# Expert slots: slot 1 turned before the first product, last slot handed on in two tiles, drains on POOL

**Trace summary.** One profiled execution on the slowest core, in us unless ns is written; L12 is line 12 of the kernel. 1 busy time (PEld: TensorE's weight loads), 2 busy tenths in 40 slices (PEclk: granted clock), 3 DMA queues, 4 the chain that ended last, 5 costly groups with the idle time before them and its releaser, 6 DMA issues.

```text
span 1145.4 us, 21174 instructions
## 1 busy us (share of the span) xinstructions
PE 1002.4 (88%) x7006; PEld 922.7 (81%) x7007; DVE 691.9 (60%) x1732; ACT 566.1 (49%) x1184; POOL 490.9 (43%) x537
## 2 busy tenths in 40 slices
PE   4899997779999998589998996999998389999994
PEld 4788886779899997578986885788887389999994
DVE  4488878545455553456765676588877355555451
ACT  5567655244454452245554554667663154454450
POOL 3145443435565565741221001254544356566563
PEclk9899998679999999789999998999998699999998
DMA  4021243212211221300121114011211301121120
GB/s 148 1 75 56 75 148 126 78 48 59 77 51 55 58 80 34 97 28 29 37 75 37 38 43 142 16 59 56 88 44 65 111 29 57 57 72 55 55 74 20
DMA packets 50803, 73.13 MB, mean 64 GB/s; under 512 B 5151, under 2 KB 43425, under 8 KB 50081
## 3 DMA queue, kind: packets, MB, share of 16 engines
q1 hardware_dynamic: 42016, 45.75, 13.5%
q0 software_dynamic: 8704, 26.29, 6.1%
HBM read 41.54 MB, written 31.00 MB: 63 GB/s over the span
## 4 chain that ended last, share of the span: by engine, by line
PE 56%; DVE 10%; POOL 3%; DMA 3%; issue 3%; ACT 3%; SPq 0%; DVEq 0%; POOLq 0%; ACTq 0%
PE banks4to L393 27%; PE bank L393 20%; PE banks4to L1456 4%; DVE pT_lo L1696 1%; PE bank L1044 1%; PE bank L1468 1%; DMA slot_z<-routed_rows 1%; POOL attn_x L1778 1%; DVE out_rows L918 1%; ACT pT_hi L1588 1%; DVE zT_lo L824 1%; DVE chunk_max L1686 1%; POOL routed_rows L773 1%; PE bank L481 1%; DVE gT_lo L835 1%
## 5 line engine op out<-in xcount | busy, mean ns | idle before, releaser
L1188 DVE TENSOR_TENSOR relu_squared<-relu 128x512 f32<-128x512 f32 x136 | 157.4, 1172 | 111.3 <-ACT relu L1139 74.5
L1239 POOL TENSOR_TENSOR hr_lo<-relu_squared,hr_hi 128x512 fp32r<-128x512 f32 x136 | 186.4, 1380 | 83.6 <-DVE relu_squared L1188 80.3
L1139 ACT ACTIVATE relu<-bank,slot_k_bias 128x256 f32<-128x256 f32 x204 | 84.8, 467 | 193.2 <-PE bank L393 153.9
L393 PE MATMUL banks4to<-v_hi,hr_hi 128*128 128x256 f32 x544 | 155.4, 286 | 3.6 <-DVE slot_out L1197 2.8
L393 PE MATMUL banks4to<-v_hi,hr_lo 128*128 128x256 f32 x544 | 152.4, 280 | 0.0
L393 PE MATMUL banks4to<-v_lo,hr_hi 128*128 128x256 f32 x544 | 152.3, 280 | 0.0
L393 PE MATMUL bank<-shT_hi,k_hi 128*128 128x256 f32 x408 | 120.4, 295 | 14.8 <-DVE shT_lo L1179 8.5
L773 POOL DMA_INDIRECT routed_rows<-out_rows,row_index x64 | 65.9, 1030 | 152.1 <-DVE row_index L906 137.4
L393 PE MATMUL bank<-shT_lo,k_hi 128*128 128x256 f32 x408 | 118.4, 290 | 0.0
L393 PE MATMUL bank<-shT_hi,k_lo 128*128 128x256 f32 x408 | 118.4, 290 | 0.0
L393 PEld LDWEIGHTS banks4to<-v_hi,hr_hi 128*128 128x128 f32 x544 | 102.4, 188 | 7.4 <-issue 7.2
(11 more groups left out here) (246 smaller groups left out, 2995.1 us busy)
## 6 DMA issues: line engine op xcount, KB each, us to landing
slot_row<-routed_rows SPq DMA_DIRECT2D x34, 258.0 KB
slot_z<-routed_rows SPq DMA_DIRECT2D x34, 256.0 KB
x_rows<-in_x SPq DMA_DIRECT2D x8, 512.0 KB, 3.9
attn_x<-x_after_ffn SPq DMA_DIRECT2D x16, 256.0 KB, 2.9
attn_out<-x_after_ffn SPq DMA_DIRECT2D x16, 256.0 KB, 2.7
x_after_attention<-attn_out SPq DMA_DIRECT2D x16, 256.0 KB, 2.1
x_rows<-x_after_attention SPq DMA_DIRECT2D x8, 512.0 KB, 4.0
raw_k<-in_k_w SPq DMA_DIRECT2D x2, 1024.0 KB
```

What stands on the lines that cost most here:

```text
L393: mm = pe.matmul(outv, w(pw), m(pm), start=(n_first and k == 0), stop=(n_last and k == 2))
L1139: last = act.activation(b.r[q % 2][:, (h % 2) * SLOT:(h % 2 + 1) * SLOT], b.bank(1 + q)[:, (h % 2) * SLOT:(h % 2 + 1) * SLOT], ACT.Relu, b ...
L1188: dve.tensor_tensor(b.sq[q % 2][:, :], b.r[q % 2][:, :], b.r[q % 2][:, :], ALU.mult).then_inc(f["sq"], 1)
L1239: pool.tensor_tensor(b.hr[p][1][:, 2 * q:2 * q + 2].rearrange("p h n -> p (h n)"), b.sq[q % 2][:, :], b.hr[p][0][:, 2 * q:2 * q + 2].rearr ...
```

**Starting point.**

| what | before |
|---|---|
| median of three runs | 1145.62 us (1143.26 to 1148.46) |
| profiled execution, its own time | 1147.45 us |
| its span in the profile | 1145.4 us |
| PE busy | 1002.4 us, 88% of the span |
| DVE, ACT, POOL busy | 60%, 49%, 43% |
| mean granted TensorE clock | 0.942 of full speed |
| chain that ended last | PE 56%, DVE 10%, POOL, DMA, ACT 3% each |

**Reference program.**

```python
hr = jnp.square(jax.nn.relu(jnp.einsum('nc,ech->enh', flat_h, K_rwkv)))   # e = 0, 1; h = 1024
out_rwkv = jnp.einsum('enh,ehc->enc', hr, V_rwkv)
out_trans = flat_h @ W1 * jax.nn.sigmoid(flat_state @ W2) @ W3
all_out = jnp.concatenate([out_rwkv, out_trans[None]], axis=0)
final = jnp.einsum('ne,enc->nc', onehot, all_out) * scale                 # onehot: the winning expert
return x + final.reshape(B, T, C)
```

```python
x = x + 0.5 * ffn(layernorm(x)); x = x + attn(layernorm(x)); x = x + 0.5 * ffn(layernorm(x))
```

**Patch.** A second pair of tiles for the transposed slot. Slot 1 is transposed into bank 6 directly after slot 0, ahead of K(0), and ScalarE and VectorE split it there too; the loads of the first two slots are issued rows first. For slot 16 V puts its second row tile into bank 7 and signals each tile; VectorE finishes each tile on its own (the token indices are copied ahead of that), and GpSimd sends each as it comes. GpSimd gets a drain after the barrier between FFN and attention, at the start of each expert phase, and ahead of each last slot's sends.

```diff
@@ -132,7 +132,8 @@
 
         b.hr = [[at(f"hr{i}_{p}", 10752 + 4096 * i + 2048 * k, [HC, SLOT], F32R) for k, p in enumerate(("hi", "lo"))]
                 for i in range(2)]
-        b.shT = [at(f"shT_{p}", 18944 + 512 * k, [CC, SLOT], F32R) for k, p in enumerate(("hi", "lo"))]
+        b.shT = [[at(f"shT{i}_{p}", w + 512 * k, [CC, SLOT], F32R) for k, p in enumerate(("hi", "lo"))]
+                 for i, w in enumerate((18944, 5632))]
         b.sz = [at(f"slot_z{i}", 19968 + 512 * i, [ST, C]) for i in range(2)]
         b.srow = [at(f"slot_row{i}", 20992 + 520 * i, [ST, ROW - C]) for i in range(2)]
         b.r = [at(f"relu{i}", 22032 + 512 * i, [2 * SLOT]) for i in range(2)]
@@ -273,6 +274,7 @@
             ffn_a_gpsimd(pool, b, s.ffn[0], b.routed[0])
             ffn_b_gpsimd(pool, b, s.ffn[0], dst[0])
             barrier(pool, 1, True)
+            pool.drain()
             attention_gpsimd(pool, b, a)
             ffn_a_gpsimd(pool, b, s.ffn[1], b.routed[1])
             ffn_b_gpsimd(pool, b, s.ffn[1], dst[1])
@@ -1012,7 +1014,9 @@
         sp.dma_start(b.srow[p][:, :, 0:ROW - C], rg[j][:, :, C:ROW]).then_inc(f["r_in"][p], 16)
 
     for j in range(2):
-        slot_in(j, j)
+        sp.dma_start(b.sz[j][:], rg[j][:, :, 0:C]).then_inc(f["s_in"][j], 16)
+    for j in range(2):
+        sp.dma_start(b.srow[j][:, :, 0:ROW - C], rg[j][:, :, C:ROW]).then_inc(f["r_in"][j], 16)
     with sp.Fori(0, (NSLOT - 3) // 2) as it:
         for par in range(2):
             slot_in(it * 2 + 2 + par, par)
@@ -1032,35 +1036,50 @@
         body(j, j % 2, j == NSLOT - 1)
 
 
+def slot_bank(b, j):
+
+    return b.bank(6 if isinstance(j, int) and j == 1 else 0)
+
+
+def out_bank(b, j, t):
+
+    return b.bank(7 if t and isinstance(j, int) and j == NSLOT - 1 else 5)
+
+
 def ffn_b_tensor(pe, b, f, s):
     cr = b.carry["pe"]
 
     def sT(j, p, loads):
         pe.wait_ge(f["s_in"][p], loads * 16)
         apart(pe, cr, loads)
-        hold(pe, f["slo"], j, cr)
+        if isinstance(j, int) and j == 1:
+            pe.wait_ge(f["rdone"], 2 * NG)
+        else:
+            hold(pe, f["slo"], j, cr)
         for c in range(CC):
             for t in range(ST):
-                mm = pe.transpose(b.bank(0)[:, c * SLOT + t * P:c * SLOT + (t + 1) * P],
+                mm = pe.transpose(slot_bank(b, j)[:, c * SLOT + t * P:c * SLOT + (t + 1) * P],
                                   b.sz[p][:, t, c * P:(c + 1) * P], b.ident[:])
         mm.then_inc(f["sT"], 1)
 
-    def K(j, e):
+    def K(j, par, e):
         for q in range(HC // 2):
             hold(pe, f["relu"], j * 4 - 3 + q, cr)
             for h in (2 * q, 2 * q + 1):
                 for c in range(CC):
                     mm = passes(pe, b.bank(1 + q)[:, (h % 2) * SLOT:(h % 2 + 1) * SLOT],
-                                lambda p: b.K[p][:, e, c, h * P:(h + 1) * P], lambda p: b.shT[p][:, c], c == 0,
+                                lambda p: b.K[p][:, e, c, h * P:(h + 1) * P], lambda p: b.shT[par][p][:, c], c == 0,
                                 c == CC - 1)
             mm.then_inc(f["Ks"], 1)
 
     def V(j, p, e):
+        final = isinstance(j, int) and j == NSLOT - 1
         for t in range(ST):
             for h in range(HC):
-                mm = passes(pe, b.bank(5)[:, t * C:(t + 1) * C], lambda q: b.hr[p][q][:, h, t * P:(t + 1) * P],
+                mm = passes(pe, out_bank(b, j, t)[:, t * C:(t + 1) * C], lambda q: b.hr[p][q][:, h, t * P:(t + 1) * P],
                             lambda q: b.V[q][:, e, h], h == 0, h == HC - 1)
-        mm.then_inc(f["Vs"], 1)
+            if final or t == ST - 1:
+                mm.then_inc(f["Vs"], 1)
 
     def expert(j):
         return pe.value_load(b.flagi[0:1, bass.ds(j, 1)], min_val=0, max_val=1)
@@ -1072,10 +1091,10 @@
         with pe.Else():
             run(1)
 
-    def Kj(j, e):
+    def Kj(j, p, e):
         pe.wait_ge(f["slo"], j + 1)
         apart(pe, cr, j)
-        either(e, lambda e: K(j, e))
+        either(e, lambda e: K(j, p, e))
 
     def Vj(j, p, e):
         pe.wait_ge(f["hrlo"], j * 4 + 4)
@@ -1085,12 +1104,12 @@
 
     def first():
         sT(0, 0, 1)
-        Kj(0, expert(0))
         sT(1, 1, 1)
+        Kj(0, 0, expert(0))
 
     def body(j, p, last):
         before, this = expert(j - 1), expert(j)
-        Kj(j, this)
+        Kj(j, p, this)
         if not last:
 
             sT(j + 1, 1 - p, (j + 1) // 2 + 1 if isinstance(j, int) else loads_of(j, p))
@@ -1103,6 +1122,7 @@
     pe.wait_ge(f["flag"], 1)
     if s:
         pe.wait_ge(s.k_lo, K_ITEMS)
+        pe.wait_ge(s.kb, 1)
     first()
     if s:
         pe.wait_ge(s.k_lo, KV_ITEMS)
@@ -1121,11 +1141,11 @@
 def ffn_b_scalar(act, b, f):
     cr = b.carry["act"]
 
-    def shi(j):
+    def shi(j, p):
         act.wait_ge(f["sT"], j + 1)
         apart(act, cr, j)
-        hold(act, f["Ks"], j * 4, cr)
-        act.copy(b.shT[0][:, :, :], b.bank(0).rearrange("p (c n) -> p c n", c=CC)).then_inc(f["shi"], 1)
+        hold(act, f["Ks"], j * 4 - 4, cr)
+        act.copy(b.shT[p][0][:, :, :], slot_bank(b, j).rearrange("p (c n) -> p c n", c=CC)).then_inc(f["shi"], 1)
 
     def relu(j, p):
         act.wait_ge(f["kbs"], j + 1)
@@ -1148,14 +1168,14 @@
                            ACT.Square).then_inc(f["hrhi"], 1)
 
     def first():
-        shi(0)
+        shi(0, 0)
+        shi(1, 1)
         relu(0, 0)
-        shi(1)
 
     def body(j, p, last):
         relu(j, p)
         if not last:
-            shi(j + 1)
+            shi(j + 1, 1 - p)
 
     slots(act, first, body)
 
@@ -1173,11 +1193,11 @@
         dve.scalar_tensor_tensor(b.kbs[p][:], b.kbias[:, 1], b.flag[:, at], b.kbt[:], ALU.mult,
                                  ALU.add).then_inc(f["kbs"], 1)
 
-    def slo(j):
+    def slo(j, p):
         dve.wait_ge(f["shi"], j + 1)
         apart(dve, cr, j)
-        dve.tensor_tensor(b.shT[1][:, :, :], b.bank(0).rearrange("p (c n) -> p c n", c=CC),
-                          b.shT[0][:, :, :].bitcast(F32), ALU.subtract).then_inc(f["slo"], 1)
+        dve.tensor_tensor(b.shT[p][1][:, :, :], slot_bank(b, j).rearrange("p (c n) -> p c n", c=CC),
+                          b.shT[p][0][:, :, :].bitcast(F32), ALU.subtract).then_inc(f["slo"], 1)
 
     def sq(j, p):
         for q in range(HC // 2):
@@ -1206,14 +1226,14 @@
             kbs(j + 1, 1 - p)
         sq(j, p)
         if not last:
-            slo(j + 1)
+            slo(j + 1, 1 - p)
         orow(j - 1, 1 - p, uses)
 
     kbs(0, 0)
-    slo(0)
+    slo(0, 0)
+    slo(1, 1)
     kbs(1, 1)
     sq(0, 0)
-    slo(1)
     for j in (1, 2):
         body(j, j % 2, False, 0)
     n0 = n[0]
@@ -1224,7 +1244,14 @@
     n[0] = n0 + NSLOT - 5
     for j in (NSLOT - 2, NSLOT - 1):
         body(j, j % 2, j == NSLOT - 1, (j - 1) // 2)
-    orow(NSLOT - 1, (NSLOT - 1) % 2, (NSLOT - 1) // 2)
+    end, p = NSLOT - 1, (NSLOT - 1) % 2
+    dve.wait_ge(f["o_out"][p], end // 2 * 16 * ST)
+    dve.wait_ge(f["r_in"][p], end // 2 * 16 + 16)
+    dve.tensor_copy(b.idx[p][:], b.srow[p][:, :, C + 1].bitcast(I32))
+    for t in range(ST):
+        dve.wait_ge(f["Vs"], end + 1 + t)
+        dve.scalar_tensor_tensor(b.o[p][:, t], out_bank(b, end, t)[:, t * C:(t + 1) * C], b.srow[p][:, t, C:C + 1],
+                                 b.srow[p][:, t, 0:C], ALU.mult, ALU.add).then_inc(f["orow"], 1)
 
 
 def ffn_b_gpsimd(pool, b, f, dst):
@@ -1252,8 +1279,17 @@
         hrlo(j, p)
         send(j - 1, 1 - p)
 
-    slots(pool, lambda: hrlo(0, 0), body)
-    send(NSLOT - 1, (NSLOT - 1) % 2)
+    def first():
+        pool.drain()
+        hrlo(0, 0)
+
+    slots(pool, first, body)
+    pool.drain()
+    end, p = NSLOT - 1, (NSLOT - 1) % 2
+    for t in range(ST):
+        pool.wait_ge(f["orow"], end + 1 + t)
+        pool.indirect_dma_start(dst, bass.IndirectOffsetOnAxis(b.idx[p][:, t:t + 1].bitcast(U32), 0), b.o[p][:, t, :],
+                                None, bounds_check=N - 1, oob_is_err=False).then_inc(f["o_out"][p], 16)
     pool.wait_ge(f["o_out"][0], 16 * ST * ((NSLOT + 1) // 2))
     pool.wait_ge(f["o_out"][1], 16 * ST * (NSLOT // 2))
 
```

**Effect.** Change in run time: -1.7%.

The changed kernel takes 1125.74 us (median of four runs, 1124.27 to 1127.60) against 1146.11 us before: 20.4 us less, ratio 0.9828 with a 95% interval of 0.9806 to 0.9849. Its profiled execution took 1124.27 us.

A forecast was written before the change was run, and what follows sets the result against it. TensorE was taken to set the pace in the slots, with the change acting only at the start and end of each expert phase. Sum: 9.0 - 1.0 + 3.4 = 11.4 us, hence 1134 us, range 1129 to 1140.

The forecast's parts named there:

- What follows, the last landing and the barrier, stays: End of each expert phase, behind the last sends: the time there was taken as unchanged, with no gain.
- the drains counted as free: GpSimd's added drains: they lie where GpSimd waits anyway, so they were given no cost in the sum.
- The slow side of the forecast: Drains hold GpSimd beyond its idle time: five at 4.89 us each add 24 us, about 1159 us; chance of slower 0.02.
- The start: Start of each expert phase: TensorE's idle time before K(1) and the slower matmuls after it go, 9.0 us in all.
- The delay: Start of each expert phase: K(0) now stands behind slot 1's load, costing 0.5 us in each FFN.
- The end of V: Behind the last V: one VectorE operation and one GpSimd issue leave the path, 1.7 us per FFN, 3.4 us in all.

**Why the prediction was wrong.**

The prediction was 1134 us, a gain of 11.4 us; the gain was 20.4 us, outside the range and on the fast side. By the traces it has two main parts: 9.7 us less at the starts of the two expert phases, which the forecast had, and 8.7 us less in GpSimd's drain at the end of the program, which it did not have. Another 2.8 us went behind the last products (3.4 us were forecast), and 1.6 us were lost in between.

- **What failed: "What follows, the last landing and the barrier, stays", and the drains counted as free.** The sum took everything behind the last send as fixed, and the new drains as costing and bringing nothing. In the kernel before, the program ends with a drain of GpSimd that takes 8.89 us, after the last byte has landed; in the changed kernel the same drain takes 0.21 us. That is the cause of the miss: 8.7 us that no term of the sum held. Without it the traces show 11 us against the forecast 11.4; that this fits so well is in part luck, as the starts brought more and the ends less than forecast, and 1.6 us went in between. The drains alone, put into the kernel before, take 8.7 us off the end and gave 1138.71 us (ratio 0.9911, 0.9875 to 0.9947); the changed kernel without them took 1133.23 us, with the end drain back at 8.89 us. The length follows the indirect DMAs since the last drain, as kernels with some of the drains taken out show: 0.21 us with 2, 2.83 us with 34, 5.61 us with 68. It stops following evenly above that: 8.89 us with 136, where an even growth of 0.082 us each would give 11.2 us.
- **The slow side of the forecast had the sign reversed.** It was that the drains hold GpSimd beyond its idle time. One of them does hold: in the second FFN the drain ahead of the last sends kept the first of the last two tiles, ready at 1115.46, waiting to about 1117.3. But what a drain takes early is not left for the drain at the end, which fell from 8.89 to 0.21 us, and most of the five fell into idle time.
- **The start: mechanism right, size a little low.** The forecast was that with slot 1 split early TensorE neither idles before K(1), slot 1's first product, nor runs its beginning at a lower clock, less 1.0 us for K(0), slot 0's first product, waiting for slot 1's load: 8.0 us in both FFNs. Measured from the first transpose of slot 0 to V(0), its second product, it was 4.5 and 5.2 us, 9.7 us. The delay did not come: K(0) starts 2.6 us after the first transpose, and 5.4 to 5.5 us after the issue of the first slot load, in both kernels and both FFNs. And the transposes of slot 1 left the path, which the sum did not credit: 0.4 us in each FFN, which stood between K(0) and K(1) beside the idle time. The first matmul of K(1) takes 0.28 us where K(0) begins at 0.57 us and 0.41 us. The first 36 matmuls of K(1) took 6.06 and 6.07 us at a granted clock of 0.72 before the change and 4.32 us at 1.00 after it. Without the idle time before K(1) the clock, at the lower of its two levels (1.2 and 2.4 GHz) up to 237.21 us in the first FFN, stays at the upper one once it has risen during K(0); before the change it fell again as K(1) began (244.84 us).
- **The end of V: mechanism right.** The forecast was that one VectorE operation and one send of the last slot leave the path, 1.7 us in each FFN. With the drain ahead of the last sends it was 1.4 and 1.5 us, in the changed kernel without that drain 1.7 us in each.
- **What the traces differ by and the change does not explain.** The attention took 234.6 us after and 236.8 us before. The changed kernel with a single drain, ahead of the last sends of the second FFN, took 239.2 us there, with the same work in the attention and no drain near it. Stretches of the attention after, then with that single drain (length, busy PE, PEld, DVE, ACT, POOL, granted clock, DMA share, GB/s):

```profile
453.61:688.17 234.56, 204.95 (x1494) 184.29 (x1494) 152.13 (x348) 115.47 (x288) 54.15 (x64) 0.96 0.16 49
```

```profile
452.94:692.13 239.19, 209.86 (x1494) 188.50 (x1494) 152.03 (x348) 115.44 (x288) 54.18 (x64) 0.94 0.16 48
```

The same 1494 matmuls take 5 us more at a mean granted clock of 0.94 than at 0.96, while VectorE and ScalarE are equal within 0.1 us. In eight traces the stretch lies between 234.5 and 239.3 us, with kernels that send the last slot tile by tile at both ends of that range; why it varies is not shown. So the 2.2 us less in the attention, like the 1.1 us less ahead of the first expert phase, are not counted as the change's. Without them the traces show 9.7 us at the two starts, 2.8 us behind the last V of both FFNs, 8.7 us in the end drain and 1.6 us lost in between (1.0 us in the slots of the first FFN, 0.5 us ahead of the second expert phase), 19.7 us, near the 20.4 us of the medians.

What the drain waits for is only partly settled. That its length follows the number of indirect DMAs is shown, and so is that all of them had landed: before the change nothing moved in the last 9.6 us. Their bytes do not matter: with 34 sends (rows of 256 floats) it took 2.83 us, and 34 scatters (rows of 514 floats) beside them added 2.78 us. Each of these DMAs has 128 rows, so DMAs and rows are not told apart. The Trainium skill (DMA: Bandwidth & Descriptors, SWDGE vs HWDGE vs iDMA) says that GpSimd writes the descriptors of such DMAs into rings that the DMA engines work off. No run here shows the rings; that the drain cleans up after them is a guess.

The Trainium skill (Perfetto Trace Analysis, DMA Instruction — SWDGE (GPSIMD)) says that the recorded end of such an instruction is the end of its descriptor writing, not of the data movement; the trace agrees, with 0.97 us recorded for a send of the first FFN and 2.41 us from its start to its landing.

**What to carry to other kernels.**

Look at the last microseconds of a program by themselves, between the last landing and the end of the span: here 9.6 us of a 1145 us kernel stood there and appeared in no busy time. Where GpSimd has issued many indirect DMAs, put drains where it idles anyway, often enough that each fits into the idle time, and not where its next work is already waited for. And when a prologue keeps an engine idle between two big products, add to the gap itself what the slower clock behind it costs: here 1.7 us for each gap of 2.5 to 3.0 us.

**What was not expected of the hardware.**

- A drain of GpSimd costs 0.21 us with 2 indirect DMAs since the last drain and some 0.082 us for each further one up to 68; with 136 it took exactly 8891 ns in three different kernels. Where between 68 and 136 it bends, and whether there is a bound of about 8.9 us, was not measured.
- Landing does not take the pile away: in the kernel before, the 68 DMAs of the first FFN had landed more than 670 us before the end drain, and it still took 8.89 us, against 5.61 us where the changed kernel had its only drain behind the first FFN, so that the 68 of the second were left. Whether a part had gone by then, as 8.89 us is less than twice 5.61 us, is open.
